# Output weights and bias product placed behind the first scores, the second batch's Q projected ahead of them, mixed weights waited for block by block

## What was changed

Seven things differ. (1) The projection of batch 0 waits for each mixed weight block just ahead of its use, where it waited for the last one first. (2) The load of the output weights `Wo` and of its bias, with the second set of spare rows, is issued in step -1, behind the load of the stacked Q; it was issued at the start. (3) The split of `Wo` goes from step -1 to step 1, the bias product (`bias_dot`) from step -1 to step 2 and its addition from step 1 to step 3. (4) Of batch 1, the Q projection (halves in steps 0 and 1) and the transposes of K (step 0) go to step -1, those of Q from step 2 to step 1. (5) V's first projection is halved between steps 0 and 1; it was whole in step 2. (6) The norm of batch 1 goes behind the Q projection of batch 0, and its scaling behind the V bias. (7) Jobs ahead of the scores take the free bank that has been unused for longest, where banks went round in turn.

```diff
--- before.py
+++ after.py
@@ -47,7 +47,7 @@
 OPERANDS = dict(norm=-10, xn=-8, xT=-6, xin=-5, half_q=-5, proj_q=-4, stack_q=-3, load_q=-1,
                 split_ctx=-5, cin=-4, half_k=-1, proj_k=0, stack_k=1, load_k=3, half_v=5, proj_v=6)
 
-SECOND = dict(stack_k=0, load_k=2, half_q=0, proj_q=1, stack_q=2, load_q=4, half_v=5, proj_v=6)
+SECOND = dict(stack_q=1, load_k=2, load_q=4, half_v=5, proj_v=6)
 
 THIRD = dict(OPERANDS, norm=-8, xn=-7)
 
@@ -98,13 +98,16 @@
     W = lambda w: [("W", w, k) for k in range(KB)]
     for job in (*W(KW), ("split_ctx", 0), ("norm", 0), ("bias", KW), ("bias", QW), ("xn", 0), ("cin", 0), ("proj", KW, 0),
                 ("xT", 0), ("vpad",), ("xin", 0), *W(QW)[:1], ("stack", KW, 0), ("stack_load", KW, 0), *W(QW)[1:],
-                ("split_ctx", 1), ("norm", 1), ("proj", QW, 0), *W(VW)[:1], ("stack", QW, 0), ("stack_load", QW, 0)):
+                ("split_ctx", 1), ("proj", QW, 0), *W(VW)[:1], ("stack", QW, 0), ("stack_load", QW, 0), ("norm", 1)):
         place(-2, *job)
-    for job in (("xn", 1), *W(VW)[1:2], ("bias", VW), *W(VW)[2:3], ("xT", 1), ("xin", 1), *W(VW)[3:], ("cin", 1),
-                ("biasT",), ("proj", KW, 1), ("Wo",), ("bias_dot",)):
+    for job in (*W(VW)[1:2], ("bias", VW), ("xn", 1), *W(VW)[2:], ("xT", 1), ("xin", 1), ("cin", 1), ("Wo_load",),
+                ("proj", KW, 1), ("half", QW, 1), ("biasT",), ("stack", KW, 1), ("proj", QW, 1)):
         place(-1, *job)
-    place(1, "bias_out")
-    place(2, "proj", VW, 0)
+    place(0, "half", VW, 0)
+    place(1, "proj", VW, 0)
+    place(1, "Wo")
+    place(2, "bias_dot")
+    place(3, "bias_out")
     for b in range(B):
         t = PAIRS * b
         for u in range(GROUPS):
@@ -121,7 +124,8 @@
                     place(t + when["half_" + name], "half", w, b)
                 if "proj_" + name in when:
                     place(t + when["proj_" + name], "proj", w, b)
-                place(t + when["stack_" + name], "stack", w, b)
+                if "stack_" + name in when:
+                    place(t + when["stack_" + name], "stack", w, b)
                 place(t + when["load_" + name], "stack_load", w, b)
             place(t + when["half_v"], "half", VW, b)
             place(t + when["proj_v"], "proj", VW, b)
@@ -155,7 +159,7 @@
 
 def build(nc, x, ctxT, Wq, Wk, Wv, WoT, bq, bk, bv, bo, mix, WgT, WuT, WdT, out):
     steps, at = plan()
-    NO_BANK = ("vpad", "bias_out", "split_ctx", "norm", "xn", "resid", "stats2", "norm2", "Wo", "ffw", "ffw_load", "x2_load", "gate", "up",
+    NO_BANK = ("vpad", "Wo_load", "bias_out", "split_ctx", "norm", "xn", "resid", "stats2", "norm2", "Wo", "ffw", "ffw_load", "x2_load", "gate", "up",
                "half", "half_out", "half_gate", "half_up", "h", "hl", "stack_load", "xin", "cin", "xres", "x1", "x2")
     HALVED = [("proj", *j[1:]) if j[0] == "half" else (j[0][5:], j[1]) for g in steps for j in at.get(g, [])
               if j[0] in ("half", "half_out", "half_gate", "half_up")]
@@ -167,12 +171,11 @@
     banked = [j for g in steps for j in at.get(g, []) if j in JOB or j[0] in ("gate", "up") and j[1] < SHARED]
     BANK, BEFORE, others = {}, {}, 0
     for n, j in enumerate(banked):
-        if n < alone:
-            BANK[j] = n % 8
+        if n < before:
+            free = range(0 if n < alone else 2, 8)
+            BANK[j] = min(free, key=lambda k: max((i for i in range(n) if BANK[banked[i]] == k), default=k - 8))
         elif j[0] == "bias_dot":
             BANK[j] = 3
-        elif n < before:
-            BANK[j] = 2 + n % 6
         elif j[0] in ("proj", "out", "gate", "up"):
             BANK[j] = 5
         else:
@@ -386,8 +389,6 @@
                     sp.dma_start(cin[:, :, :], columns(ctxT[0])).then_inc(c_in, 16)
                     sp.dma_start(xin[:, :], x[0]).then_inc(x_in, 16)
             sp.dma_start(Wn[VW][:, :, :], columns(Wv)).then_inc(w_in[VW], 16)
-            sp.dma_start(Wn[3][:, :, :], columns(WoT)).then_inc(w_in[3], 16)
-            sp.dma_start(bob[:, :], bo).then_inc(bo_in, 16)
 
             def spare_rows(i):
 
@@ -440,6 +441,10 @@
                             if src is kqL:
                                 ended(sp, *j)
                             sp.dma_start(rows[:, part], src[w][:, :, :].bitcast(F32)).then_inc(stack_written[w], 16)
+                    if j[0] == "Wo_load":
+                        sp.dma_start(Wn[3][:, :, :], columns(WoT)).then_inc(w_in[3], 16)
+                        sp.dma_start(bob[:, :], bo).then_inc(bo_in, 16)
+                        spare_rows(1)
                     if j[0] == "stack_load":
                         w = j[1]
                         r = b % RING
@@ -454,8 +459,6 @@
                         sp.dma_start(st[:, :, :, :].rearrange("p u m t -> p (u m t)").bitcast(F32),
                                      scr[w, b % 2].rearrange("q s u m t -> (q s) (u m t)")
                                      ).then_inc(stack_in[w][r], 16)
-                        if (w, b) == (QW, 0):
-                            spare_rows(1)
                     if j[0] == "xres":
 
                         since(sp, x2n_ready, b)
@@ -877,10 +880,12 @@
 
         @block.tensor
         def _(pe):
-            def product(out_, lhs, rhs, n, part=None):
+            def product(out_, lhs, rhs, n, part=None, ready=None):
 
 
                 for i in range(n) if part is None else part:
+                    if ready is not None:
+                        ended(pe, *ready, i)
                     for k, (l, r) in enumerate(((0, 0), (0, 1), (1, 0))):
                         last = pe.matmul(out_, lhs(l, i), rhs(r, i), start=(i == k == 0), stop=(i == n - 1 and k == 2))
                 return last
@@ -888,15 +893,14 @@
             def projection(w, b, part):
 
                 ps = PS[:, BANK[("proj", w, b)], :]
-                if b == 0:
-                    ended(pe, "W", w, KB - 1)
                 if w == QW:
                     ended(pe, "xT", b)
                     X = (xTH, xTL)
                 else:
                     pe.wait_ge(low_ctx, b + 1)
                     X = (cH[b % 2], cL[b % 2])
-                return product(ps, lambda p, i: X[p][:, i, :], lambda p, i: (WH, WL)[p][w][:, i, :], KB, part)
+                return product(ps, lambda p, i: X[p][:, i, :], lambda p, i: (WH, WL)[p][w][:, i, :], KB, part,
+                               ("W", w) if b == 0 else None)
 
             def output(b, part):
 
```

## What the kernel has to compute

```python
x = x + xattn(layernorm(x), ctx, ctx, Wq, bq, Wk, bk, Wv, bv, interference, amp, Wo, bo)
x = x + ffn(layernorm(x), W_gate, W_up, W_down)

# xattn: 16 heads, dk = 8, M = 4 values per channel
qh, kh, vh = proj(q, Wq, bq), proj(k, Wk, bk), proj(v, Wv, bv)      # (b, h, s, dk, M)
z = z + 0.1 * amp[0] * einsum('bhsdi,hij->bhsdj', z, interference)  # for z in qh, kh, vh
scores = einsum('bhqdm,bhkdm->bhqkm', qh, kh) / sqrt(dk)
weights = softmax(scores, axis=3)                                   # over the keys
out = einsum('bhqkm,bhkdm->bhqdm', weights, vh) @ Wo.T + bo
# ffn
h = silu(x @ W_gate.T) * (x @ W_up.T);  y = h @ W_down.T
```

## The kernel as it stood

| what | value |
|---|---|
| time, median of 3 runs | 428.53 us (426.28 to 429.58) |
| time of the profiled execution | 428.6 us |
| its span in the trace | 426.8 us |
| TensorE (PE) busy | 407.0 us, 95% |
| TensorE weight loads (PEld), overlapping | 318.0 us, 75% |
| VectorE (DVE) busy | 260.6 us, 61% |
| ScalarE (ACT) busy | 170.1 us, 40% |
| GpSimd (POOL) busy | 56.9 us, 13% |
| granted TensorE clock, mean | 0.995 of full speed |
| DMA | 65.44 MB, mean 153 GB/s |

### One profiled run, no edit

How to read it: one execution, slowest core, us unless ns; L and a number is a source line. 1 busy time by engine, 2 the same in 40 slices (tenths; PEclk the granted TensorE clock), 3 DMA queues, 4 the chain that set the end, 5 groups by cost and what they waited for, 6 DMA issues and landing times. The chain is left out here.

```text
span 426.8 us, 9139 instructions
## 1 busy us (share of the span) xinstructions
PE 407.0 (95%) x3612; PEld 318.0 (75%) x3612; DVE 260.6 (61%) x518; ACT 170.1 (40%) x374; POOL 56.9 (13%) x97
## 2 busy tenths in 40 slices
PE   8899999999999999997998999999999999999996
PEld 8785767777777767675766778688878888888875
DVE  4675779789889888887798556745323125222212
ACT  3441356555556555554665643424211111111110
POOL 2404222213212212212212100000000000000000
PEclk9999999999999999999999999999999999999999
DMA  9977875765666674699333153593120005000002
GB/s 226 370 224 265 250 250 181 240 186 161 240 208 219 214 221 150 208 346 329 114 108 100 52 167 109 167 342 85 26 74 0 1 2 197 2 0 0 2 0 98
DMA packets 64227, 65.44 MB, mean 153 GB/s; under 512 B 6857, under 2 KB 49865, under 8 KB 62121
## 3 DMA queue, kind: packets, MB, share of 16 engines
q1 hardware_dynamic: 61176, 64.30, 47.2%
q0 software_dynamic: 2048, 0.54, 0.6%
q10 hardware_dynamic: 960, 0.02, 0.1%
HBM read 43.20 MB, written 22.02 MB: 153 GB/s over the span
## 5 line engine op out<-in xcount | busy, mean ns | idle before, releaser
L589 ACT ACTIVATE PT<-PS 128x512 f32<-128x512 f32 x128 | 69.5, 595 | 73.2 <-PE PS L959 71.3
L757 DVE TENSOR_REDUCE mx<-PS 128x4 f32<-128x512 f32 x128 | 82.2, 684 | 21.5 <-PE PS L950 21.3
L546 POOL DMA_DIRECT2D Qst<-nmT x64 | 36.9, 580 | 155.0 <-ACT nmT L555 154.8
L950 PEld LDWEIGHTS PS<-Kst,Qst 24*128 24x128 f32 x512 | 33.7, 187 | 27.1 <-issue 23.8
L734 DVE SCALAR_TENSOR_TENSOR cin<-xin,PS 128x512 f32<-128x512 f32 (+1 forms) x22 | 15.1, 688 | 59.3 <-ACT xin L575 59.2
L950 PE MATMUL PS<-Kst,Qst 24*128 24x128 f32 x512 | 42.7, 285 | 3.6 <-DMA Qst<-nmT 2.3
L959 PE MATMUL PS<-Qst,Kst 26*128 26x128 f32 x512 | 42.7, 285 | 0.0
L575 ACT ACTIVATE xin<-PS 128x512 f32<-128x512 f32 (+1 forms) x22 | 13.2, 598 | 66.3 <-PE PS L885 64.3
L982 PE MATMUL PS<-PT,Vpad 128*32 128x128 f32 x1024 | 38.0, 278 | 0.4 <-ACT reg L596 0.4
L885 PE MATMUL PS<-x2H,gH 128*128 128x512 f32 (+1 forms) x88 | 35.1, 399 | 1.4 <-DVE kq L742 1.1
L959 PEld LDWEIGHTS PS<-Qst,Kst 26*128 26x128 f32 x512 | 33.7, 187 | 1.8 <-issue 1.8
(11 more groups left out here) (125 smaller groups left out, 781.2 us busy)
## 6 DMA issues: line engine op xcount, KB each, us to landing
stack_scratch<-kqH SPq DMA_DIRECT2D x32, 256.0 KB, 3.0
Kst<-stack_scratch SPq DMA_DIRECT2D x8, 1024.0 KB, 5.4
Qst<-stack_scratch SPq DMA_DIRECT2D x8, 1024.0 KB, 5.1
stack_scratch<-kqL SPq DMA_DIRECT2D x16, 256.0 KB, 3.6
fin<-in_WgT_dram SPq DMA_DIRECT2D x10, 256.0 KB, 3.1
fin<-in_WuT_dram SPq DMA_DIRECT2D x10, 256.0 KB, 3.6
fin<-in_WdT_dram SPq DMA_DIRECT2D x10, 256.0 KB, 4.7
cin<-in_ctxT_dram SPq DMA_DIRECT2D x8, 256.0 KB, 5.5
```

Of the source, the lines that this page charges most:

```text
L546: pool.dma_start(Qst[slot(j[1])][RROWS + p:P:SLOT, u, :, :].bitcast(F32), nmT[q % 2][4 * M * p:4 * M * (p + 1), :].bitcast(F32)).then_inc( ...
L589: act.activation(PT[e % PTN][:, k, :, :], PS[:, 2 + k, :].rearrange("p (c t) -> p c t", c=4), ACT.Exp, scale=DK ** -0.5).then_inc(exp_read ...
L757: dve.tensor_reduce(mx[:, 2 * i + k, :], PS[:, k, :].rearrange("p (m t) -> p m t", m=M), AX.X, ALU.max, negate=True).then_inc(max_ready, 1)
L950: last = pe.matmul(PS[:, h, m * S:m * S + S], Q[SLOT * q:SLOT * q + RROWS, u, m, :], K[SLOT * q:SLOT * q + RROWS, u, m, :], start=True, st ...
```

## On the chip

The kernel now needs 0.69% more time.

The changed kernel takes 431.74 us (median of 14 executions, 428.86 to 434.11) against 428.59 us before (14 executions): ratio 1.0069, 95% interval 1.0046 to 1.0092. It is slower, by 3.15 us. Executions more than 1.5% above the fastest of the same kernel count as slow and are left out of every ratio. The profiled execution has a span of 429.5 us where the one before had 426.8.

The account below looks back on a forecast made before the run. TensorE, busy 95% of the span, was taken as the bound; gaps of 1.46, 0.80 and 0.69 us gave 2.95, less 0.19 for the stacked Q's load 2.76, of which 2.3 let through: 426.2 us, range 423.2 to 429.3.

Parts of the forecast that it names:

- a gain of 2.76 us: Ahead of the first scores: 2.95 us of TensorE gaps won, less 0.19 given back waiting for the stacked Q's load.
- 2.3 were let through: Whole kernel: 2.3 us of the 2.76 reach the time, as the rest is mostly TensorE's; gives 426.2 us.
- three gaps of TensorE: Before first scores: Q projection's wait for mixed blocks 1.46, mixing product's for its PSUM bank 0.80, batch 1's transposes' for VectorE 0.69.
- forecast 34.39: Start of the first scores, set by the stacked Q's load chain moving up 1.46; TensorE alone would allow 34.20.
- strongest rival: Output weights land late, ScalarE's copy delays first shift and transposes, bias product holds TensorE between scores: 430.5 us; no separate chance.
- the 1.46 us of the wait for the weight blocks: First Q projection: waiting block by block removes the whole gap, and the stacked Q's load chain moves up by 1.46.
- the output weights compete with the loads of the stacks: Stack loads before first scores: 1 MB of output weights no longer competes, which may hide the stacked Q's wait (0.19 us).

## Afterwards

### Why the prediction was wrong

The forecast was 426.2 us (423.2 to 429.3) from a gain of 2.76 us, of which 2.3 were let through. The kernel took 431.74 instead of 428.59 us.

**The main cause.** The change moves a 4.54 us subtraction on GpSimd (the low part of the output weights) from ahead of the first scores to right in front of GpSimd's first transfer of the score maxima. The maxima were ready at 42.1 us; GpSimd issued them from 46.51, together with 2 MB of loads that the same subtraction had held; they landed in 5.5 to 5.6 us, and TensorE stood 4.19 us. In the kernel before the same transfer was issued at 42.93, landed in 4.7 to 5.0 us beside one such load, and was 3 us early. With the subtraction on VectorE and everything else as changed, the kernel took 427.02 us, ratio 0.9966 (0.9936 to 0.9995) to the kernel before: 4.7 us less than the changed kernel (the kernel before took 428.59 and 428.54 us in the two sets). That run settles which instruction it was. It harms in two ways: with the maxima issued ahead of it on GpSimd the kernel took 429.63 us, since the subtraction then held a VectorE copy and TensorE stood 1.49 us for that. With the large loads held back until the maxima had landed, these landed in 1.7 to 1.9 us and the 4.19 us fell to 0.65, though the issue stayed late; the kernel took 429.97 us.

**The gaps to be won.** The prediction took three gaps of TensorE, 1.46, 0.80 and 0.69 us, as won. In the changed kernel all three are gone, while 0.91 and 0.48 us came in ahead of the first scores, which began at 34.59 (forecast 34.39, before 36.60). TensorE reached the end of step 4 at 52.92 - 4.19 = 48.73, where the kernel before began step 5 at 51.45: 2.7 us ahead. The size of this term was right up to there.

**The step that failed: what stands in front of the maxima.** The prediction's strongest rival was a late landing of the output weights, ScalarE's copy of them ahead of the maxima, and the bias product holding TensorE, at 430.5 us; that this lies near the measured 431.74 is luck. ScalarE had no wait for the weights (they landed at 39.86 and its copy at 40.04 followed its work before without a gap). The copy did stand in front of the maxima, for about 1.6 us (TensorE had them transposed at 40.21, ScalarE took them up at 41.84), but they were ready at 42.1, sooner than the 42.6 of the kernel before. The bias product can stay where it was put (427.02 us with it there). The one consumer of that copy, GpSimd's subtraction, is in no term of the prediction, though it takes 4.51 us in the kernel before. GpSimd goes through its jobs in order, and the next one was the transfer.

**The clock was not in the sum.** After the 4.19 us in which TensorE stood, the granted clock was 0.50, its lower level of 1.2 GHz, until 59 us. Steps 5 and 6, which hold the same instructions in both kernels, took 60.40 - 52.92 = 7.48 us instead of 56.61 - 51.45 = 5.16: 2.3 us more. With 36 useless transposes in the wait the clock stayed at 1.00, these steps took 57.74 - 52.95 = 4.79 us, and the time fell from 431.74 to 428.65 us, though the second scores started no earlier. The Trainium skill, in TensorE: Matmul & The Clock Gate, section What's actually happening, says that a gate sets TensorE's clock by how busy it has been of late; the filled wait agrees.

**The account.** In the profiled pair TensorE was 2.72 us ahead at the end of step 4; the wait took 4.19 and the slow clock 2.32, which makes it 3.79 us behind at step 7 (60.40 against 56.61). About 1.1 us come back near 200 us, where both kernels wait for a transfer of maxima, 2.29 us before and 1.18 after, and both have 3.4 us at the low clock behind it. What is left, 3.79 - 1.11 = 2.68, is the difference of the spans, 429.5 - 426.8 = 2.7.

**That a gap saved is time saved.** The prediction passed the 1.46 us of the wait for the weight blocks on in full, to the load of the stacked Q too. With that wait taken block by block alone the kernel took 430.49 us, ratio 1.0030 (0.9997 to 1.0064): no gain. VectorE took the Q projection up only 0.39 us earlier. Ahead of it in its order stood the low part of the next batch's context, which landed at 20.77, and the norm of that batch. In the changed kernel VectorE took the projection up at 21.13 instead of 23.47. Two parts of the change are at work there: the norm goes behind, and the 1 MB of output weights is no longer loaded ahead of the context, which lands at 17.15. The norm's place alone is not enough: with it kept behind and the output weights loaded at the start again, the context landed at 21.27, VectorE took the projection up at 22.57, and TensorE waited 1.29 us. What each of the two is worth by itself was not measured. The prediction has the output weights compete with the loads of the stacks. In the kernel before they had landed at 17.86, 13 us before the load of the stacked Q was issued; the load they delayed was that of the context.

**What the other parts are worth.** With the output weights and the bias product back ahead of the scores and the rest of the change kept, the kernel took 428.19 us, ratio 0.9987 (0.9954 to 1.0021): no difference that can be measured. With them among the scores and no subtraction on GpSimd it was 427.02 against 428.54 us. The gain of this change is thus small, about 1.5 us. In the profiled executions this kernel is 2.13 us ahead of the kernel before at step 7, close to the 2.3 forecast, and 0.7 of them are lost near 200 us, where its clock is low for 6.8 us instead of 3.4. Whether it needs the bias product among the scores is open, since the intervals of the two runs overlap. In the two traces the second scores come 2.15 us later with the weights and the product ahead; about 0.9 of it is there at the first scores, behind TensorE's wait for the late context, and a wait of 1.13 us for VectorE at 46.74 makes most of the rest. One reading of the rows: with the product ahead VectorE waits 3.69 us for the first scores (3.34 in the kernel before) and is then the engine that TensorE waits for, and the product among the scores gives it time to catch up (1.74 us idle in the changed kernel). That was not tried by itself.

### What to carry to other kernels

When a job moves, follow every engine that takes part in it, the nearly idle ones too, and ask what stands behind the job in each engine's order: a 4.5 us instruction on an engine that is 13% busy cost 4.7 us, because a small transfer stood behind it. Ask also what its end sets free at once: large loads that start together with a small, urgent one took it from 1.7 to 1.9 us of landing to 5.5 to 5.6. Where a load is moved, look also at what was queued behind it: here the context of the next batch landed at 17.15 us instead of 20.72. Add to a wait of TensorE what it does to the granted clock: here 4.2 us of waiting cost at least 2.3 us more.

### What the runs showed of the hardware

- A long GpSimd instruction can hold a VectorE copy. With the subtraction (44.27 to 48.81) running, a copy of 128x16 floats from SBUF to SBUF lasted 1.95 us and ended at 48.87; without it, 0.17 or 0.18. In the changed kernel the same copy, begun 0.21 us before the subtraction's end, lasted 0.25 us and ended at 46.61 against 46.57. VectorE's maxima over 128x512 floats in PSUM, begun under the same instruction at 45.59, took their usual 1.29 us for two. The Trainium skill, in SBUF — State Buffer, section Who interferes with whom, says that a VectorE copy in a two-port mode and a GpSimd instruction take turns at a shared pair of ports, one wholly blocked until the other ends, while a reduction never contends. This case's trace agrees in both.
- The length of one gap does not tell whether the clock falls. It fell to 0.50 behind gaps of 4.19 us, of 1.74 us (the wait block by block alone, about 38 to 41.5 us) and of 1.49 us (the maxima issued first, 0.50 from 50 to 56 us), and stayed full behind 1.46 us (the kernel before, at 20.45), 1.29 and 1.13 us (the output weights and bias product back ahead of the scores), 0.65 us (the loads held back) and 0.55 us (the subtraction on VectorE). Near 200 us it fell behind 1.18 us in the changed kernel (0.60 and 0.55 from 202 to 206 us) and stayed full behind 1.21 us in the kernel with the wait block by block alone.
- The executions of one kernel differ by their granted clock. Of the 31 of the kernel before in the first set of runs, the 8 with a mean clock of 1.00 have a median of 426.2 us, the 13 at 0.991 and below one of 429.8. None of the 14 of the changed kernel reached 0.999. A difference of 1% can be a matter of the clock that TensorE is granted, not of the work.
- The same subtraction of 128x2048 floats took 4.54 us on GpSimd and 2.28 us on VectorE.
